# Cross-attention: exponentials read from PSUM sixteen to a step, with their row sums accumulated, and the scores made in two halves

## The chip, the cores and the metric

The kernel runs on one core of a Trainium2 chip. The time of a kernel is the device time of one execution in microseconds; a kernel is timed several times and its median is compared. Five engines work side by side, each through its own queue in order: TensorE (PE in the rows; PEld is its loading of weights), VectorE (DVE), ScalarE (ACT), GpSimd (POOL) and SyncE (SP), which here only issues transfers. They wait for one another through semaphores.

## The reference

One transformer block with conditioning, on 4 batches of 1024 tokens of width 256, 16 heads of 64, and a context of 64 tokens of width 192. The part at issue is the second line:

```python
x = _attn(attn_in, attn_in, sa_wq, sa_wkv, sa_wo, sa_bo) + x        # self-attention
x = _attn(cross_in, ctx_n, ca_wq, ca_wkv, ca_wo, ca_bo) + x         # cross-attention
h = gelu(ffn_in @ ff_w1 + ff_b1); x = h @ ff_w2 + ff_b2 + x

def _attn(xq, ctx, wq, wkv, wo, bo):
    q = rope(heads(xq @ wq)); k, v = heads(split(ctx @ wkv)); k = rope(k)
    a = softmax(q k^T * DH ** -0.5)
    return (a v) @ wo + bo
```

## The kernel before

The program goes through phases one after the other: a start (first normalisation, and the keys and values of the context, which go to memory as `k_ctx` and `v_ctx`), the self-attention, a projection (`po`), the cross-attention (`ca`), a projection (`pc`) and the feed-forward part. The change is in `phase_cross_attention` alone.

There a step t (0 to 31) is one batch and one pair of heads: 1024 tokens of queries against 64 keys for each of the two heads. The loop `for t in range(-3, PAIRS + 3)` is written out in each engine's queue, and the engines work on different steps at a time. The order of an engine's work is the order of the code; there is no scheduler.

- `queries(t + 3, i)`: TensorE makes the queries of step t + 3 into `ca_work` (PSUM), in two halves of 512 tokens, each of six products (high and low parts of weights and inputs).
- `raw_rows`: ScalarE copies a half to `ca_q_rows` (line 1514). SP then swaps even and odd rows by two transfers into `ca_q_swapped` (line 1413).
- `cosine`: VectorE multiplies the half in PSUM by the cosine into `ca_q_rope` (line 1549). GpSimd multiplies the swapped rows by the sine (line 1441) and adds them to `ca_q_rope` (line 1445).
- `score(t)`: TensorE makes 8 x 128 columns of scores, in PSUM, two banks (line 1468). They can be overwritten by step t + 1 when they have been read.
- Softmax before: VectorE takes the maximum of each row and head (line 1559), subtracts it into `ca_probs` (line 1565), ScalarE takes the exponential in place (line 1522), VectorE sums it (line 1572) and takes the reciprocal (line 1574), and GpSimd multiplies by it (line 1436).
- `turn`: TensorE transposes the probabilities into `ca_turned` (PSUM); ScalarE rounds them to `ca_p_hi` (line 1527), VectorE takes the rest `ca_p_lo` (line 1578); `outputs` multiplies both with the values (line 1488), ScalarE copies the result to `ca_o_sb` (line 1534) and SP stores it.

Every fourth step a new set of query weights is loaded (`weights`) and split into `ca_w_hi` (line 1508) and `ca_w_lo` (line 1542). `load(t)` brings a step's keys and values in four transfers, `next_weights.load` the weights of the projection behind this phase (1 MB and a bias). `after(engine, counter, t, n)` waits until the n-th event of step t has happened, `done` does the same where step t exists.

Of the kernel before, what the change touches and what calls it, by code (L numbers as in the profile page):

```python
# [1328 lines left out]
def phase_cross_attention(nc, io, keep, sem, k_dram, v_dram, o_dram, next_weights):  # L1329

    with ExitStack() as ctx:
# [14 lines left out]
        row_max = several("row_max", 2, [P, KT, 2], F32)  # L1346
        sums = several("sums", 2, [P, KT, 2], F32)
# [15 lines left out]
        s_sin, s_rope, s_score, s_max, s_shift, s_exp, s_total, s_recip, s_norm, s_turn, s_phi, s_plo, s_pv, s_o = (  # L1363
            Counter(sem(f"ca_{n}"), 1) for n in ("sin", "rope", "score", "max", "shift", "exp", "total", "recip", "norm",
# [16 lines left out]
        with nc.Block() as block:  # L1381
            @block.sync
            def _(sp):
# [19 lines left out]
                weights(1)  # L1403
                sp.wait_ge(s_zero, 2 * RING)
                for t in range(3):
                    load(t)
                next_weights.load(sp)
                for t in steps:
                    if real(t + 2):
                        wait(s_evac, t + 2, 2)  # L1410
                        wait(s_rope, t, 1)
                        for par in range(2):
                            sp.dma_start(z_swap[t % 2][par:P:2], z[t % 2][1 - par:P:2]).then_inc(s_swap[t % 2].sem, 16)
                    if real(t - 3):
# [33 lines left out]
            def _(pe):  # L1448
# [14 lines left out]
                def score(t):  # L1463
                    after(pe, s_kv[t % RING], t // RING, 4)
                    after(pe, s_rope, t, 1)
                    done(pe, s_shift, t - 1, 1)
                    for qt in range(KT):
                        mm = nc.tensor.matmul(scores[:, qt].rearrange("p h m -> p (h m)"), q[t % 4][:, qt * P:(qt + 1) * P],
                                              k[t % RING][:], start=True, stop=True)
                    mm.then_inc(s_score.sem, 1)  # L1470
# [20 lines left out]
                for t in steps:  # L1491
                    if real(t):
                        score(t)
                    if real(t + 3):
                        queries(t + 3, 0)
                    if real(t - 2):
                        outputs(t - 2)
                    if real(t - 1):
                        turn(t - 1)
                    if real(t + 3):  # L1500
                        queries(t + 3, 1)

            @block.scalar
            def _(act):
# [34 lines left out]
            def _(dve):  # L1539
# [5 lines left out]
                def cosine(t, i):  # L1545
                    after(dve, s_evac, t, i + 1)
                    if i == 0:
                        done(dve, s_score, t - 4, 1)
                    nc.vector.tensor_tensor(q[t % 4][:, halves[i]], work[:, halves[i]], cos[:, halves[i]], ALU.mult) \
                      .then_inc(s_cos.sem, 1)  # L1550

                dve.wait_ge(s_in, 32)
                low_w(0)
                for t in steps:
                    u = t % 2
                    if real(t):
                        after(dve, s_score, t, 1)
                        done(dve, s_shift, t - 2, 1)
                        nc.vector.tensor_reduce(by_row(row_max[u]), segments(scores), AX.X, ALU.max).then_inc(s_max.sem, 1)
                    if real(t + 2):  # L1560
                        cosine(t + 2, 1)
                    if real(t):
                        after(dve, s_max, t, 1)
                        done(dve, s_turn, t - 2, 1)
                        nc.vector.tensor_tensor(segments(probs[u]), segments(scores), spread(row_max[u]), ALU.subtract) \
                          .then_inc(s_shift.sem, 1)
                    if real(t + 3):
                        cosine(t + 3, 0)
                    if real(t):
                        after(dve, s_exp, t, 1)  # L1570
                        done(dve, s_norm, t - 2, 1)
                        nc.vector.tensor_reduce(by_row(sums[u]), segments(probs[u]), AX.X, ALU.add).then_inc(s_total.sem, 1)
                        after(dve, s_total, t, 1)
                        nc.vector.reciprocal(by_row(sums[u]), by_row(sums[u])).then_inc(s_recip.sem, 1)
                    if real(t - 1):
                        after(dve, s_phi, t - 1, 1)
                        done(dve, s_pv, t - 3, 1)
                        nc.vector.tensor_tensor(p_lo[(t - 1) % 2][:], turned[:], as_f32(p_hi[(t - 1) % 2][:]), ALU.subtract) \
                          .then_inc(s_plo.sem, 1)
# [258 lines left out]
```

## Time and profile before

| | |
|---|---|
| three timed runs | 2361.28 us median, 2355.34 to 2364.29 |
| profiled execution, its own time | 2355.79 us |
| its span, first to last instruction | 2354.0 us |
| TensorE busy | 92% of the span |
| GpSimd busy | 73% |
| VectorE busy | 64% |
| ScalarE busy | 47% |
| first and last maximum of the cross-attention | start at 1805.5 and 2014.3 us |

The rows come from the profiled execution and its times are compared with that execution's own. Busy shares are averages over all phases; what bounds one phase is read in its own stretch. In a row, `out<-in` names the tiles, and in square brackets stands how long the engine was idle before and what ended it.

### The profile page before, as it was taken

How to read it: one execution, taken by the hardware profiler on the slowest of the kernel's cores; microseconds unless marked ns; L12 is line 12 of the kernel's file. 1: busy time of each engine (PE TensorE's matmuls, PEld its weight loads, DVE VectorE, ACT ScalarE, POOL GpSimd, SP SyncE). 2: the span in 40 equal slices, each digit the busy share in tenths (PEclk: the TensorE clock that was granted, in tenths of full speed). 3: DMA queues.
4: the chain of work that ended last, by engine and by line, in shares of the span. 5: the costliest groups of instructions: out<-in, count | busy, mean ns of one | idle time of the engine just before them, and what ended most of it. 6: DMA issues, size and time to landing. Idle time of an engine off the chain costs nothing. (4 is left out here: it accounts for less than half of the span.)

```text
span 2354.0 us, 34988 instructions
## 1 busy us (share of the span) xinstructions
PE 2172.8 (92%) x13356; PEld 1443.3 (61%) x13356; DVE 1517.6 (64%) x1749; ACT 1108.1 (47%) x1115; POOL 1723.1 (73%) x784
## 2 busy tenths in 40 slices
PE   5489999999999999999999999997695999597998
PEld 4245555555555555555555555553694888597888
DVE  5476767666676667666766676671694999596322
ACT  4234544454445444544454445443343566344544
POOL 8248888898889888988888888897355999353111
PEclk9689999999999999999999999998897999898999
DMA  4411211211121112112211121111642554541000
GB/s 140 152 59 45 86 51 64 82 63 46 64 73 63 55 63 82 56 49 74 69 55 64 58 79 54 55 37 37 223 163 100 180 173 168 189 162 36 18 27 27
DMA packets 127991, 196.62 MB, mean 84 GB/s; under 512 B 37040, under 2 KB 92080, under 8 KB 123504
## 3 DMA queue, kind: packets, MB, share of 16 engines
q1 hardware_dynamic: 127856, 194.77, 24.4%
q8 instruction: 90, 1.47, 0.3%
q14 instruction: 45, 0.37, 0.1%
HBM read 95.64 MB, written 47.71 MB: 61 GB/s over the span
## 5 line engine op out<-in xcount | busy, mean ns | idle before, releaser
L1128 POOL TENSOR_TENSOR sums<-sums,probs 128x1024 f32<-128x1024 f32 x384 | 990.9, 2580 | 174.0 <-ACT probs L925 149.0
L1016 DVE TENSOR_REDUCE maxima<-tops 128x2 f32<-128x1024 f32 x505 | 618.8, 1225 | 471.5 <-PE tops L861 468.7
L925 ACT ACTIVATE probs<-scores 128x2048 f32<-128x2048 f32 x256 | 480.5, 1877 | 506.1 <-PE scores L882 506.1
L896 PE MATMUL o_ps<-probs,v_tokens 128*64 128x512 f32 x2048 | 492.5, 602 | 0.0
L896 PEld LDWEIGHTS o_ps<-probs,v_tokens 128*64 128x64 f32 x2048 | 129.9, 136 | 251.3 <-issue 251.0
L861 PE MATMUL tops<-k_hi,q_hi 64*128 64x512 f32 x1010 | 227.7, 447 | 8.0 <-DVE maxima L1016 7.2
L878 PE MATMUL scores<-q_hi,k_hi 64*128 64x512 f32 x1024 | 202.4, 391 | 3.5 <-DVE maxima L1016 3.0
L878 PE MATMUL scores<-q_hi,k_lo 64*128 64x512 f32 x1024 | 202.4, 391 | 0.0
L878 PE MATMUL scores<-q_lo,k_hi 64*128 64x512 f32 x1024 | 201.5, 389 | 0.0
L1123 POOL TENSOR_TENSOR sums<-probs 128x1024 f32<-128x1024 f32 x64 | 154.5, 2414 | 13.2 <-ACT probs L925 13.2
L882 PE MATMUL scores<-neg_max,fold_ones 64*128 64x512 f32 x1024 | 160.8, 391 | 0.0
L861 PEld LDWEIGHTS tops<-k_hi,q_hi 64*128 64x128 f32 x1010 | 95.3, 185 | 87.7 <-issue 44.2
L811 PE MATMUL work<-xt_hi,wqk_hi 128*128 128x512 f32 x256 | 117.4, 459 | 30.1 <-DVE wqk_lo L1057 20.0
L1647 POOL TENSOR_TENSOR ff_x_bias<-x_rows,ff_bias 128x256 f32<-128x256 f32 x32 | 27.8, 900 | 159.1 <-DVE ff_out_sb L1724 152.9
L811 PEld LDWEIGHTS work<-xt_hi,wqk_hi 128*128 128x128 f32 x256 | 49.6, 194 | 137.4 <-issue 94.3
L1715 DVE TENSOR_TENSOR ff_h_lo<-ff_hidden,ff_h_hi 128x512 fp32r<-128x512 f32 x64 | 44.3, 692 | 133.2 <-ACT ff_h_hi L1663 133.2
L1116 POOL TENSOR_TENSOR k_rotated<-k_rotated,sin 128x1024 f32<-128x1024 f32 x32 | 105.5, 3297 | 13.2 <-DMA k_rotated<-k_rows 13.2
L882 PEld LDWEIGHTS scores<-neg_max,fold_ones 64*128 64x128 f32 x1024 | 97.1, 186 | 21.5
L878 PEld LDWEIGHTS scores<-q_lo,k_hi 64*128 64x128 f32 x1024 | 96.5, 184 | 21.9
L878 PEld LDWEIGHTS scores<-q_hi,k_lo 64*128 64x128 f32 x1024 | 96.3, 184 | 22.1
L878 PEld LDWEIGHTS scores<-q_hi,k_hi 64*128 64x128 f32 x1024 | 96.8, 185 | 19.6 <-ACT probs L925 3.8
L1116 POOL TENSOR_TENSOR q_rotated<-q_rotated,sin 128x1024 f32<-128x1024 f32 x32 | 76.2, 2382 | 41.8 <-DMA q_rotated<-q_rows 41.8
(188 smaller groups left out, 4730.5 us busy)
## 6 DMA issues: line engine op xcount, KB each, us to landing
q_rotated<-q_rows SPq DMA_DIRECT2D x64, 256.0 KB, 2.3
k_rotated<-k_rows SPq DMA_DIRECT2D x64, 256.0 KB, 2.6
divisor<-inv_d SPq DMA_DIRECT2D x64, 256.0 KB, 3.9
o_self<-o_raw SPq DMA_DIRECT2D x32, 512.0 KB, 2.9
po_o_raw<-o_self SPq DMA_DIRECT2D x16, 1024.0 KB, 4.8
ca_q_swapped<-ca_q_rows SPq DMA_DIRECT2D x64, 256.0 KB, 2.4
o_cross<-ca_o_sb SPq DMA_DIRECT2D x32, 512.0 KB, 3.1
pc_o_raw<-o_cross SPq DMA_DIRECT2D x16, 1024.0 KB, 4.8
```

Source lines behind the costliest of these rows:

```text
L811: mm = nc.tensor.matmul(work[:], w[:, k, zz], x[:, k, first:first + HALF], start=(m == 0), stop=(m == len(steps) - 1))
L861: mm = nc.tensor.matmul(scan_bank(p, n)[:, h], q_hi[pu][head[h], qt * P:(qt + 1) * P], k_hi[pu][head[h], half(j)], start=True, stop=True)
L878: nc.tensor.matmul(scores[:, j, h], k[head[h], keys], q[head[h], half(hf)], start=(m == 0), stop=False)
L882: mm = nc.tensor.matmul(scores[:, j, h], fold[head[h]], neg[hf][head[h]], start=False, stop=True)
L896: mm = nc.tensor.matmul(o_ps[head[h]], tokens[:, 2 * kp + j, dims], probs[s % 2][:, j, h], start=(s % 4 == 0 and j == 0), stop=(s % 4 == 3 ...
L925: nc.scalar.activation(probs[s % 2][:], scores[:], ACT.Exp, scale=SCALE).then_inc(s_exp.sem, 1)
L1016: nc.vector.tensor_reduce(maxima[:, qt // 4, j, :, qt % 4:qt % 4 + 1], scan_bank(p, n), AX.X, ALU.max) \
L1116: nc.gpsimd.tensor_tensor(z_rot[n][:], z_rot[n][:], sin[:], ALU.mult).then_inc(s_sin.sem, 1)
L1123: nc.gpsimd.tensor_tensor(sums[hf][:], probs[s % 2][:, 0], probs[s % 2][:, 1], ALU.add) \
L1128: nc.gpsimd.tensor_tensor(sums[hf][:], sums[hf][:], probs[s % 2][:, j], ALU.add) \
L1647: nc.gpsimd.tensor_tensor(x_bias[:, j], src, bias_row[:], ALU.add).then_inc(s_xb.sem, 1)
L1715: nc.vector.tensor_tensor(h_lo[:, i % ring], hidden[:, i % ring], as_f32(h_hi[:, i % ring]), ALU.subtract).then_inc(s_lo.sem, 1)
```

## The change

The maximum is not subtracted any more. VectorE takes it for one half of the scores (four of the eight query tiles, one PSUM bank), multiplies it by minus the scale into a small tile `ca_bias`, and ScalarE takes the exponentials out of PSUM, one for each query tile and head (16 of 128 rows x 64 columns), with scale and bias, and lets the engine accumulate each row's sum into `ca_sums` as it goes. The subtraction and the sum on VectorE go away. The rounding of the transposed probabilities moves from ScalarE to VectorE. The scores are made in two halves, with the first half of the next queries between them. At the phase's start SP issues its transfers in another order, and the next phase's weights are loaded at step 2.

The core of the diff (counters and the renamed calls of `done` are left out):

```diff
@@ SP @@
                 weights(0)
                 ...
-                weights(1)
                 sp.wait_ge(s_zero, 2 * RING)
-                for t in range(3):
-                    load(t)
-                next_weights.load(sp)
+                load(0)
                 for t in steps:
+                    if t == 2:
+                        next_weights.load(sp)
                     if real(t + 2):
                         ...
+                    if t == -2:
+                        weights(1)
+                    if t in (-2, -1):
+                        load(t + 3)
@@ TensorE @@
-                def score(t):
-                    after(pe, s_kv[t % RING], t // RING, 4)
-                    after(pe, s_rope, t, 1)
-                    done(pe, s_shift, t - 1, 1)
-                    for qt in range(KT):
+                def score(t, part):
+                    if part == 0:
+                        after(pe, s_kv[t % RING], t // RING, 4)
+                        after(pe, s_rope, t, 1)
+                    done(pe, s_exp, t - 1, part + 1)
+                    for qt in range(part * KT // 2, (part + 1) * KT // 2):
                 ...
                     if real(t):
-                        score(t)
+                        score(t, 0)
                     if real(t + 3):
                         queries(t + 3, 0)
+                    if real(t):
+                        score(t, 1)
@@ ScalarE @@
                     if real(t):
-                        after(act, s_shift, t, 1)
-                        nc.scalar.activation(flat(probs[t % 2]), flat(probs[t % 2]), ACT.Exp, scale=SCALE) \
-                          .then_inc(s_exp.sem, 1)
-                    if real(t - 1):
-                        after(act, s_turn, t - 1, 1)
-                        done(act, s_pv, t - 3, 1)
-                        nc.scalar.activation(p_hi[(t - 1) % 2][:], turned[:], ACT.Copy).then_inc(s_phi.sem, 1)
+                        done(act, s_turn, t - 2, 1)
+                        done(act, s_norm, t - 2, 1)
+                        u = t % 2
+                        for part in range(2):
+                            after(act, s_bias, t, part + 1)
+                            for qt in range(part * KT // 2, (part + 1) * KT // 2):
+                                for h in range(2):
+                                    one = slice(h, h + 1)
+                                    last = nc.scalar.activation(probs[u][:, qt, h], scores[:, qt, h], ACT.Exp, scale=SCALE,
+                                                                bias=bias[u][:, qt, one], accum_out=sums[u][:, qt, one])
+                            last.then_inc(s_exp.sem, 1)
@@ VectorE @@
+                def top(t, part):
+                    u, half = t % 2, slice(part * KT // 2, (part + 1) * KT // 2)
+                    after(dve, s_score, t, part + 1)
+                    done(dve, s_exp, t - 2, part + 1)
+                    nc.vector.tensor_reduce(row_max[u][:, half].rearrange("p a h -> p (a h)"),
+                                            scores[:, half].rearrange("p a h m -> p (a h) m"), AX.X, ALU.max) \
+                      .then_inc(s_max.sem, 1)
+                    after(dve, s_max, t, part + 1)
+                    nc.vector.tensor_scalar(bias[u][:, half].rearrange("p a h -> p (a h)"),
+                                            row_max[u][:, half].rearrange("p a h -> p (a h)"), -SCALE, None, ALU.mult) \
+                      .then_inc(s_bias.sem, 1)
                 ...
                     if real(t):
-                        after(dve, s_score, t, 1)
-                        done(dve, s_shift, t - 2, 1)
-                        nc.vector.tensor_reduce(by_row(row_max[u]), segments(scores), AX.X, ALU.max).then_inc(s_max.sem, 1)
+                        top(t, 0)
+                        top(t, 1)
                     if real(t + 2):
                         cosine(t + 2, 1)
-                    if real(t):
-                        after(dve, s_max, t, 1)
-                        done(dve, s_turn, t - 2, 1)
-                        nc.vector.tensor_tensor(segments(probs[u]), segments(scores), spread(row_max[u]), ALU.subtract) \
-                          .then_inc(s_shift.sem, 1)
                     if real(t + 3):
                         cosine(t + 3, 0)
+                    if real(t - 1):
+                        after(dve, s_turn, t - 1, 1)
+                        done(dve, s_pv, t - 3, 1)
+                        nc.vector.tensor_copy(p_hi[(t - 1) % 2][:], turned[:]).then_inc(s_phi.sem, 1)
+                        after(dve, s_phi, t - 1, 1)
+                        nc.vector.tensor_tensor(p_lo[(t - 1) % 2][:], turned[:], as_f32(p_hi[(t - 1) % 2][:]),
+                                                ALU.subtract).then_inc(s_plo.sem, 1)
                     if real(t):
-                        after(dve, s_exp, t, 1)
-                        done(dve, s_norm, t - 2, 1)
-                        nc.vector.tensor_reduce(by_row(sums[u]), segments(probs[u]), AX.X, ALU.add).then_inc(s_total.sem, 1)
-                        after(dve, s_total, t, 1)
+                        after(dve, s_exp, t, 2)
                         nc.vector.reciprocal(by_row(sums[u]), by_row(sums[u])).then_inc(s_recip.sem, 1)
                 ...
```

One step in the middle of the loop, in ScalarE's queue before (a name with s_ca_ is the semaphore that an instruction waits for):

```order
L1514 ACTIVATE ca_q_rows<-ca_work 128x512 [waits s_ca_swap0,s_ca_proj]
L1522 ACTIVATE ca_probs<-ca_probs 128x1024 [waits s_ca_shift]
L1527 ACTIVATE ca_p_hi<-ca_turned 128x1024 [waits s_ca_pv,s_ca_turn]
L1514 ACTIVATE ca_q_rows<-ca_work 128x512 [waits s_ca_proj]
L1534 ACTIVATE ca_o_sb<-ca_o_ps 128x1024 [waits s_ca_store1,s_ca_pv]
```

And the same step now:

```order
L1522 ACTIVATE ca_q_rows<-ca_work 128x512 [waits s_ca_swap0,s_ca_proj]
L1537 ACTIVATE ca_probs,ca_sums<-ca_scores,ca_bias 128x64 [waits s_ca_bias,s_ca_norm,s_ca_turn]
L1537 ACTIVATE ca_probs,ca_sums<-ca_scores,ca_bias 128x64 x7
L1537 ACTIVATE ca_probs,ca_sums<-ca_scores,ca_bias 128x64 [waits s_ca_bias]
L1537 ACTIVATE ca_probs,ca_sums<-ca_scores,ca_bias 128x64 x7
L1522 ACTIVATE ca_q_rows<-ca_work 128x512 [waits s_ca_proj]
L1546 ACTIVATE ca_o_sb<-ca_o_ps 128x1024 [waits s_ca_store1,s_ca_pv]
```

The exponential over the whole tile has become sixteen in two groups, each group behind its own half of the bias; the rounding to `ca_p_hi` is gone from between it and the second `ca_q_rows`.

The same step in VectorE's queue before:

```order
L1559 TENSOR_REDUCE ca_row_max<-ca_scores 128x16 [waits s_ca_shift,s_ca_score]
L1549 TENSOR_TENSOR ca_q_rope<-ca_work,ca_cos 128x512 [waits s_ca_evac]
L1565 TENSOR_TENSOR ca_probs<-ca_scores,ca_row_max 128x1024 [waits s_ca_turn,s_ca_max]
L1549 TENSOR_TENSOR ca_q_rope<-ca_work,ca_cos 128x512 [waits s_ca_score,s_ca_evac]
L1572 TENSOR_REDUCE ca_sums<-ca_probs 128x16 [waits s_ca_norm,s_ca_exp]
L1574 RECIPROCAL ca_sums<-ca_sums 128x16 [waits s_ca_total]
L1578 TENSOR_TENSOR ca_p_lo<-ca_turned,ca_p_hi 128x1024 [waits s_ca_pv,s_ca_phi]
```

And now:

```order
L1568 TENSOR_REDUCE ca_row_max<-ca_scores 128x8 [waits s_ca_exp,s_ca_score]
L1572 TENSOR_SCALAR ca_bias<-ca_row_max 128x8 [waits s_ca_max]
L1568 TENSOR_REDUCE ca_row_max<-ca_scores 128x8 [waits s_ca_exp,s_ca_score]
L1572 TENSOR_SCALAR ca_bias<-ca_row_max 128x8 [waits s_ca_max]
L1561 TENSOR_TENSOR ca_q_rope<-ca_work,ca_cos 128x512 [waits s_ca_evac]
L1561 TENSOR_TENSOR ca_q_rope<-ca_work,ca_cos 128x512 [waits s_ca_score,s_ca_evac]
L1590 CAST ca_p_hi<-ca_turned 128x1024 [waits s_ca_pv,s_ca_turn]
L1592 TENSOR_TENSOR ca_p_lo<-ca_turned,ca_p_hi 128x1024 [waits s_ca_phi]
L1596 RECIPROCAL ca_sums<-ca_sums 128x16 [waits s_ca_exp]
```

The maximum has become two with a small multiplication behind each, subtraction and sum are gone, and the rounding (CAST) stands in front of `ca_p_lo`, both ahead of the reciprocal.

SP's queue at the start of the phase before, from the third step's keys to the second set of swaps:

```order
L1396 DMA ca_keys<-k_ctx 64x64
L1397 DMA ca_values<-v_ctx 64x2x64
L1396 DMA ca_keys<-k_ctx 64x64
L1397 DMA ca_values<-v_ctx 64x2x64
L156 DMA pc_w_raw<-in_ca_wo 128x8x256
L156 DMA pc_bias<-in_ca_bo 128x256
L1413 DMA ca_q_swapped<-ca_q_rows 64x1024 [waits s_ca_evac]
L1413 DMA ca_q_swapped<-ca_q_rows 64x1024
L1413 DMA ca_q_swapped<-ca_q_rows 64x1024 [waits s_ca_evac]
L1413 DMA ca_q_swapped<-ca_q_rows 64x1024
L1390 DMA ca_w_raw<-in_w_cross 128x256 [waits s_ca_wlo]
```

And now, from the first step's keys to the second swap:

```order
L1398 DMA ca_keys<-k_ctx 64x64 [waits s_ca_zero]
L1399 DMA ca_values<-v_ctx 64x2x64
L1398 DMA ca_keys<-k_ctx 64x64
L1399 DMA ca_values<-v_ctx 64x2x64
L1414 DMA ca_q_swapped<-ca_q_rows 64x1024 [waits s_ca_evac]
L1414 DMA ca_q_swapped<-ca_q_rows 64x1024
L1392 DMA ca_w_raw<-in_w_cross 128x256 [waits s_ca_wlo]
L1398 DMA ca_keys<-k_ctx 64x64
L1399 DMA ca_values<-v_ctx 64x2x64
L1398 DMA ca_keys<-k_ctx 64x64
L1399 DMA ca_values<-v_ctx 64x2x64
L1414 DMA ca_q_swapped<-ca_q_rows 64x1024 [waits s_ca_evac]
```

The first swap had twelve transfers of keys and values and the next phase's weights ahead of it; now it has four transfers of keys and values, and the second set of query weights comes behind it.

## Rows read from the trace of the kernel before

**Rows 1.** The page: busy us, share of the span and instructions of each engine.

```profile
PE 2172.8 (92%) x13356; PEld 1443.3 (61%) x13356; DVE 1517.6 (64%) x1749; ACT 1108.1 (47%) x1115; POOL 1723.1 (73%) x784
```

**Rows 2.** The scores tile: ns min/median/max of one, first and last start.

```profile
L1559 DVE TENSOR_REDUCE ca_row_max<-ca_scores x32: 1162/1211/1225, 1805.5 to 2014.3; 128x16 f32<-128x1024 f32 x32
```

**Rows 3.** Windows: stretch, length, busy us of each engine, granted clock, DMA.

```profile
1780.00:1803.00 23.00, 11.88 (x41) 8.76 (x42) 4.22 (x7) 3.78 (x7) 5.91 (x3) 0.72 0.38 121
1900.00:1950.00 50.00, 50.00 (x307) 43.85 (x307) 45.58 (x54) 29.37 (x38) 49.06 (x23) 1.00 0.53 184
2015.00:2032.00 17.00, 8.68 (x33) 6.22 (x31) 5.53 (x6) 5.84 (x6) 2.21 (x2) 0.80 0.26 92
```

**Rows 4.** Lines, 1820 to 2000 us, GpSimd: busy us, mean ns, idle before.

```profile
L1441 POOL TENSOR_TENSOR ca_q_swapped<-ca_q_swapped,ca_sin 128x1024 f32<-128x1024 f32 x27 | 64.8, 2398 | 2.3 <-DMA ca_q_swapped<-ca_q_rows 1.8
L1445 POOL TENSOR_TENSOR ca_q_rope<-ca_q_rope,ca_q_swapped 128x1024 f32<-128x1024 f32 x27 | 64.2, 2377 | 2.1
...
L1436 POOL TENSOR_TENSOR ca_probs<-ca_probs,ca_sums 128x1024 f32<-128x1024 f32 x26 | 50.8, 1953 | 0.0
```

**Rows 5.** Lines, 1820 to 2000 us, VectorE.

```profile
L1549 DVE TENSOR_TENSOR ca_q_rope<-ca_work,ca_cos 128x512 f32<-128x512 f32 x53 | 36.0, 680 | 0.0
L1572 DVE TENSOR_REDUCE ca_sums<-ca_probs 128x16 f32<-128x1024 f32 x27 | 32.9, 1220 | 14.3 <-ACT ca_probs L1522 14.3
L1565 DVE TENSOR_TENSOR ca_probs<-ca_scores,ca_row_max 128x1024 f32<-128x1024 f32 x27 | 32.8, 1214 | 0.0
...
L1578 DVE TENSOR_TENSOR ca_p_lo<-ca_turned,ca_p_hi 128x1024 fp32r<-128x1024 f32 x26 | 30.2, 1161 | 0.0
...
L1574 DVE RECIPROCAL ca_sums<-ca_sums 128x16 f32<-128x16 f32 x27 | 6.8, 253 | 0.9
```

**Rows 6.** Lines 501 and 181: tensor_scalar on VectorE, ns min/median/max.

```profile
L501 DVE TENSOR_SCALAR n_var_eps<-n_moments x8: 170/170/353, 6.6 to 59.0; 128x4 f32<-128x4 f32 x8
...
L181 DVE TENSOR_SCALAR pc_ln_xn<-x_rows,pc_ln_moments,pc_ln_rstd x32: 406/826/837, 2063.1 to 2148.0; 128x256 f32 x24, 128x256 f32<-128x256 f32 x8
```

**Rows 7.** Lines by shape, whole span, ScalarE: busy us, mean ns, idle before.

```profile
L1659 ACT ACTIVATE ff_hidden<-ff_h_ps,ff_b 128x512 f32<-128x512 f32 x64 | 44.1, 690 | 92.5 <-PE ff_h_ps L1676 92.4
...
L1514 ACT ACTIVATE ca_q_rows<-ca_work 128x512 f32<-128x512 f32 x64 | 38.1, 596 | 69.0 <-PE ca_work L1459 61.3 <-DMA ca_q_swapped<-ca_q_rows 7.3
...
L1522 ACT ACTIVATE ca_probs<-ca_probs 128x1024 f32<-128x1024 f32 x32 | 34.0, 1061 | 44.6 <-DVE ca_probs L1565 44.6
...
L1534 ACT ACTIVATE ca_o_sb<-ca_o_ps 128x1024 f32<-128x1024 f32 x32 | 32.7, 1022 | 3.3 <-PE ca_o_ps L1488 3.3
L1527 ACT ACTIVATE ca_p_hi<-ca_turned 128x1024 fp32r<-128x1024 f32 x32 | 32.3, 1009 | 4.8 <-PE ca_turned L1476 4.8
```

**Rows 8.** Timeline of ScalarE in a step: start us, us, operation.

```profile
1897.78 0.60 ACT L1514 ACTIVATE ca_q_rows<-ca_work 128x512 f32<-128x512 f32 x1
1898.27 1.02 ACT L1534 ACTIVATE ca_o_sb<-ca_o_ps 128x1024 f32<-128x1024 f32 x1
```

**Rows 9.** Timeline of ScalarE in the next projection, two pointer operands.

```profile
2108.10 0.77 ACT L212 ACTIVATE xt_hi<-pc_ln_turned,mod_c,mod_a 128x512 f32 x1
2108.76 0.78 ACT L210 ACTIVATE pc_ln_y<-pc_ln_turned,mod_c,mod_a 128x512 f32<-128x512 f32 x1
```

**Rows 10.** Timelines of GpSimd, ScalarE and SP at the phase's start.

```profile
1797.02 2.34 POOL L1441 TENSOR_TENSOR ca_q_swapped<-ca_q_swapped,ca_sin 128x1024 f32<-128x1024 f32 x1 [19.07 <-DMA ca_q_swapped<-ca_q_rows]
...
1785.69 0.60 ACT L1514 ACTIVATE ca_q_rows<-ca_work 128x512 f32<-128x512 f32 x1 [1.18 <-PE ca_work L1459]
...
1789.26 0.41 ACT L1508 ACTIVATE ca_w_hi<-ca_w_raw 128x256 fp32r<-128x256 f32 x1
...
1788.21 0.60 SPq L1397 DMA_DIRECT2D ca_values<-v_ctx  x1
...
1790.18 3.04 SPq L1413 DMA_DIRECT2D ca_q_swapped<-ca_q_rows  x4
```

**Rows 11.** The swapped tile: its transfers.

```profile
DMA to landing us min/median/max: 2.2/2.4/6.1
```

More of the change, by code:

```diff
@@ L1346, in phase_cross_attention @@
         row_max = several("row_max", 2, [P, KT, 2], F32)
+        bias = several("bias", 2, [P, KT, 2], F32)
         sums = several("sums", 2, [P, KT, 2], F32)
@@ L1362, in phase_cross_attention @@
         s_kv = [Counter(sem(f"ca_kv{b}"), 4, 16) for b in range(RING)]
-        s_sin, s_rope, s_score, s_max, s_shift, s_exp, s_total, s_recip, s_norm, s_turn, s_phi, s_plo, s_pv, s_o = (
-            Counter(sem(f"ca_{n}"), 1) for n in ("sin", "rope", "score", "max", "shift", "exp", "total", "recip", "norm",
+        s_score, s_max, s_bias, s_exp = (Counter(sem(f"ca_{n}"), 2) for n in ("score", "max", "bias", "exp"))
+        s_sin, s_rope, s_recip, s_norm, s_turn, s_phi, s_plo, s_pv, s_o = (
+            Counter(sem(f"ca_{n}"), 1) for n in ("sin", "rope", "recip", "norm",
                                                  "turn", "phi", "plo", "pv", "o"))
@@ L1547, in cosine @@
                     if i == 0:
-                        done(dve, s_score, t - 4, 1)
+                        done(dve, s_score, t - 4, 2)
                     nc.vector.tensor_tensor(q[t % 4][:, halves[i]], work[:, halves[i]], cos[:, halves[i]], ALU.mult) \
                       .then_inc(s_cos.sem, 1)
+                def top(t, part):
[9 more added lines that the diff above has]
+                      .then_inc(s_bias.sem, 1)
                 dve.wait_ge(s_in, 32)
@@ L1556, in _ @@
                     if real(t):
-                        after(dve, s_score, t, 1)
-                        done(dve, s_shift, t - 2, 1)
-                        nc.vector.tensor_reduce(by_row(row_max[u]), segments(scores), AX.X, ALU.max).then_inc(s_max.sem, 1)
+                        top(t, 0)
+                        top(t, 1)
                     if real(t + 2):
                         cosine(t + 2, 1)
-                    if real(t):
-                        after(dve, s_max, t, 1)
-                        done(dve, s_turn, t - 2, 1)
-                        nc.vector.tensor_tensor(segments(probs[u]), segments(scores), spread(row_max[u]), ALU.subtract) \
-                          .then_inc(s_shift.sem, 1)
                     if real(t + 3):
                         cosine(t + 3, 0)
+                    if real(t - 1):
[5 more added lines that the diff above has]
+                                                ALU.subtract).then_inc(s_plo.sem, 1)
                     if real(t):
-                        after(dve, s_exp, t, 1)
-                        done(dve, s_norm, t - 2, 1)
-                        nc.vector.tensor_reduce(by_row(sums[u]), segments(probs[u]), AX.X, ALU.add).then_inc(s_total.sem, 1)
-                        after(dve, s_total, t, 1)
+                        after(dve, s_exp, t, 2)
                         nc.vector.reciprocal(by_row(sums[u]), by_row(sums[u])).then_inc(s_recip.sem, 1)
[L1575 to L1579, printed above, removed]
                     if (t + 2) % B == 0 and real(t + 2 + B):
```

## The prediction

> **What bounds the kernel now.** I read the page's totals first: TensorE is busy 92% of the span, GpSimd 73%, VectorE 64%, ScalarE 47% [rows 1]. These are averages over phases with different limits, and the change touches one phase. The row of the first reduction of the scores says where that is: 32 of them (one a step) start between 1805.5 and 2014.3 us, so a step takes (2014.3 - 1805.5)/31 = 6.74 us and the whole loop is about 9% of the span [rows 2]. The windows then show what is full in it: between 1900 and 1950 us TensorE has no idle time, GpSimd is busy 49.06 of 50 us, VectorE 45.58, ScalarE 29.37, at a granted clock of 1.00, the 2.4 GHz level [rows 3]. Two engines are at their limit at once. GpSimd's three operations of a step have means of 2398, 2377 and 1953 ns, 6.73 us together, and in the 27 steps between 1820 and 2000 us it idled 2.3, 2.1 and 0.0 us in front of them [rows 4]. So no step can become shorter than about 6.7 us: the change removes nothing from TensorE (the same matmuls in another order) and nothing from GpSimd. Time can only be won at the loop's two ends, where the windows are not full: before 1803 us TensorE works 11.88 of 23 us, and after 2015 us 8.68 of 17 us [rows 3].
>
> **The change, part by part.**
>
> *VectorE.* It loses the subtraction (1214 ns) and the sum (1220 ns), and gets the rounding of the probabilities, whose nearest row is the subtraction p_lo from the same PSUM tile, 1161 ns [rows 5]. The maximum over 1024 columns (1211 ns, [rows 2]) becomes two over 512; the cosine product over 512 columns has 680 ns, and I take that for each. Two multiplications over 8 elements come in. The sum for a step, with 0.08 us of each operation under the next: maxima 2 x 0.60, multiplications 2 x 0.17, waits on its own results 4 x 0.04, cosines 2 x 0.60, rounding 1.08, p_lo 1.08, reciprocal 0.25: 5.3 us instead of some 6.1 (45.58 of 50 us of a 6.74 us step, [rows 3]). It now waits for the second half of the scores, but with 1.4 us to spare in a step; I cost this at nothing. The cover is thin: rounding, p_lo and reciprocal of one step lie one behind the other between the transposes and the next normalisation.
>
> *The small multiplication* (bias) is bounded from below by the tensor_scalar over 4 elements, 170 ns, and from above by the same row's worst, 353 ns [rows 6]. Neither uses up the 1.4 us. I take 0.17.
>
> *ScalarE* is where the change is decided. It loses the exponential over 1024 columns (1061 ns) and the rounding (1009 ns) and gets sixteen exponentials over 64 columns, each with its own bias column and a sum written out [rows 7]. What stays costs by start-to-start times: q_rows to o_sb 0.49 us (twice a step [rows 8]), o_sb 1.02 less the 0.11 that lies under the next [rows 7, 9], and a quarter of w_hi (0.1, [rows 10]): 2.0 us a step. One exponential: 512 columns cost 596 ns without a pointer operand, 690 with one (the bias of the Gelu) [rows 7] and 775 with two [rows 9]; so a pointer adds 0.09 us. From 512 to 1024 columns the time grows by 0.83 ns a column (596 and 1022 ns, [rows 7]), so 64 columns with one pointer take 690 - 448 x 0.83 = 318 ns. Back to back, an operation starts about 0.11 us before the one in front of it ends (0.77 us long, 0.66 to the next [rows 9]), so 0.21 us from start to start. Writing the sum out appears nowhere in this trace. From below it is nothing: 16 x 0.21 + 2.0 = 5.4 us, less than a step. From above, the sum waits until the exponential has ended (the 0.11 us of overlap is lost) and then costs the fixed part of an operation, 596 - 512 x 0.83 = 0.17 us, so 0.21 + 0.28 = 0.49: 16 x 0.49 + 2.0 = 9.8 us. The nearest rows are operations without a pointer, which follow one another 0.06 us later than their columns alone would make them (0.49 - 512 x 0.83, [rows 8]); handing a sum over has no columns, but a read and a write, so I take it twice, 0.13: an exponential costs 0.34 us, sixteen 5.44, the step 5.44 + 2.0 = 7.44 us. ScalarE becomes the bound, and the step grows by 7.44 - 6.74 = 0.70 us; over 31 steps that is **+21.7 us**. Behind the exponentials in its queue stand the second q_rows of a step and o_sb; the first of these feeds the swap and GpSimd, so GpSimd will wait where it never waited.
>
> The Trainium skill (ScalarE: Activation LUTs, What ACT_TABLE_LOAD costs) gives an ACTIVATE with a pointer bias as 280 ns + 0.833 ns a column, with 93 ns of overlap back to back. The trace agrees on the pointer (690 ns against 706 by the page). By the page alone an exponential is 0.24 us, sixteen make 3.8 and the step would stay at 6.7; it gives no price for the accumulated sum, on which all of this turns.
>
> *The order of the loads.* Before, SP issues weights, the keys and values of three steps (12 transfers at 0.6 us [rows 10]) and the next phase's weights before the first swap. The q_rows of step 0 are ready at 1785.69 + 0.60 = 1786.3, but the swap is issued at 1790.18 and GpSimd's first product starts at 1797.02 [rows 10]. From then on GpSimd runs without a gap [rows 4], so its start sets the loop's. After, only step 0's keys and values stand ahead of that swap, 2.4 us of issuing that end long before the q_rows are there. The swap goes at 1786.4, its second half 0.6 later, and lands after the median 2.4 us, at 1789.4: 7.6 us earlier. If it landed after the longest 6.1 us, the gain would be 3.9 [rows 11]. I take **-7.5 us**. The second set of weights, moved behind the swap, is covered: its rounding ran at 1789.26 [rows 10], behind step 1's q_rows, and may now run a microsecond later, while the first scores wait for GpSimd until 1794. What was pushed back, the next phase's 1 MB, goes out ahead of step 4's swap and can hold it for up to 6.1 - 2.4 = 3.7 us; with ScalarE as the bound GpSimd has about 0.7 us a step to make that up. I take +1.
>
> *The tail.* In the last step nothing hides the softmax. Before: maximum 1.21, subtraction 1.21, exponential 1.06, sum 1.22, 4.7 us [rows 2, 5, 7]. After: half a maximum and the bias 0.85, sixteen exponentials 5.44, and the rounding 0.15 longer on VectorE: 6.4 us. **+1.7 us**.
>
> **The sum** is 21.7 - 7.5 + 1 + 1.7 = +17 us. It is made against the profiled execution's own 2355.8 us (span 2354.0), which gives 2373. That execution lies 5.5 us under the median of the three timed runs, 2361.3, and near their lowest; against the median I forecast **2378 us**, 0.7% slower.
>
> **The rivals.** *The sums cost next to nothing*, and this one ends on the other side. If an exponential with its sum costs at most (6.7 - 2.0)/16 = 0.29 us, ScalarE fits under GpSimd, the step stays at 6.7 and only the ends count: -7.5 + 1 = -6.5 us, 2355 against the median (no change by my bound). For it: every pair of ScalarE operations in this trace overlaps by 0.1 us. Against it: none of them hands a sum over, and 0.08 us is all there is for it.
>
> *The sum waits for its exponential to end.* At 0.42 to 0.49 us the step is 8.7 to 9.8 us: +61 to +96, and with the start (-6.5) and a tail longer by 3 to 4, 2419 to 2455 against the median. For it: a sum over 64 columns isn't known until the last has passed. Against it: nothing here shows such a drain on ScalarE.
>
> *VectorE's small multiplication is caught behind GpSimd.* TensorE's scores wait for it through the exponentials, twice a step. The tensor_scalar of the normalisation is 406 ns at best and 826 at its median [rows 6]. If each of the 64 waited on average half of one GpSimd operation (1.1 us), VectorE's step would be 5.3 + 2.2 = 7.5 us, and with the start 31 x 0.76 - 6.5 = +17, 2378, the forecast's time by another way; it decides from a wait of 0.7 us each. Against it stands the 353 ns of the small one [rows 6]. The Trainium skill (SBUF — State Buffer, Who interferes with whom) says that a tensor_scalar in a 2-port mode fully blocks behind a GpSimd instruction. By that rule the price is the 1.1 us above; the trace agrees for the large one and not for the small one.
>
> *Still faster than the loads alone*: with fewer VectorE accesses GpSimd might shorten its 6.73 us; it would need another 5 us over the loop to pass 0.5%, and no row shows it.
>
> **How the numbers follow.** Forecast 0.45 (exponential 0.30 to 0.41 us), cheap sums 0.30, sums that wait 0.15, VectorE behind GpSimd 0.10. I can tell a change of more than 0.5%, 11.8 us, from none. The forecast's lower quarter lies under that bound (below 0.33 us an exponential), all of the cheap sums but a sixth (0.05, faster), and a part of the VectorE case: same 0.40, faster 0.05, slower 0.55. The range runs from 2348 (cheap sums on an execution as fast as the profiled one, 2355.8 - 7.5) to 2425 (0.43 us an exponential). Outside it I leave about 0.05 below and 0.13 above. The likeliest case alone spans 2357 to 2414.
>
> **What would show it.** Right: ScalarE busy nearly all of a step, exponentials 0.34 us apart, GpSimd waiting for the swap some 0.7 us a step, first product on GpSimd near 1789.5, reductions 7.4 us apart. Wrong: exponentials under 0.29 us apart and GpSimd still without a gap (cheap sums); VectorE's multiplications at 1 us; or a first product near 1797, which would take the gain at the start away.

## The result and the profile after

The changed kernel took 2389.7 us (median of 4 runs) against 2360.1 for the kernel before in the same session: ratio 1.0126, 95% interval 1.0100 to 1.0151, so slower by more than 0.5%. The forecast was 2378 us in a range of 2348 to 2425. The time lies in the range; the way to it was another one.

The first view answers to [rows 3]: windows of the kernel after, with each engine's busy time.

```profile
1780.00:1803.00 23.00, 18.29 (x79) 14.12 (x80) 9.63 (x16) 9.79 (x41) 13.95 (x6) 0.91 0.27 93
1900.00:1950.00 50.00, 45.43 (x265) 38.88 (x264) 42.15 (x55) 41.91 (x213) 40.86 (x19) 0.97 0.44 151
2015.00:2032.00 17.00, 14.89 (x89) 12.22 (x88) 16.30 (x23) 15.69 (x83) 15.25 (x8) 1.00 0.50 174
```

In the middle no engine is full any more: TensorE fell from 50.00 to 45.43 us of 50, GpSimd from 49.06 to 40.86, and ScalarE, the forecast's bound, is busy 41.91. So the step is set by handovers (one engine waiting for what another makes), not by one engine's work. GpSimd's sine product, one a step, accounts for the whole difference (tile view, ns min/median/max, first and last start; then its first one in the timeline):

```profile
L1446 POOL TENSOR_TENSOR ca_q_swapped<-ca_q_swapped,ca_sin x32: 2342/2388/2447, 1788.8 to 2032.2; 128x1024 f32<-128x1024 f32 x32
```

```profile
1788.82 2.36 POOL L1446 TENSOR_TENSOR ca_q_swapped<-ca_q_swapped,ca_sin 128x1024 f32<-128x1024 f32 x1 [12.16 <-DMA ca_q_swapped<-ca_q_rows]
```

Before, the first started at 1797.02 [rows 10] and the last at 2003.9. The start came 8.2 us sooner (6.9 of them less waiting for the swap, 12.16 against 19.07; the rest was there ahead of the phase). From first to last it is 243.4 us in place of 206.9, or 7.85 us a step in place of 6.67: +36.5. From the last to the end of the span, 352.2 in place of 350.1: +2.1. Together +30.4, which is the difference of the two spans (2384.4 and 2354.0).

Where the 36.5 us went shows in three lists between 1820 and 2000 us, now 22 steps in place of 27: GpSimd's lines (to [rows 4]), VectorE's (to [rows 5]) and the longest waits.

```profile
L1450 POOL TENSOR_TENSOR ca_q_rope<-ca_q_rope,ca_q_swapped 128x1024 f32<-128x1024 f32 x22 | 52.6, 2389 | 9.6 <-DVE ca_q_rope L1561 8.5
L1446 POOL TENSOR_TENSOR ca_q_swapped<-ca_q_swapped,ca_sin 128x1024 f32<-128x1024 f32 x22 | 52.5, 2387 | 17.4 <-DMA ca_q_swapped<-ca_q_rows 16.9
L1441 POOL TENSOR_TENSOR ca_probs<-ca_probs,ca_sums 128x1024 f32<-128x1024 f32 x23 | 44.2, 1921 | 7.7 <-DVE ca_sums L1596 7.7
```

```profile
L1572 DVE TENSOR_SCALAR ca_bias<-ca_row_max 128x8 f32<-128x8 f32 x44 | 38.1, 865 | 1.5
L1568 DVE TENSOR_REDUCE ca_row_max<-ca_scores 128x8 f32<-128x512 f32 x44 | 29.4, 668 | 11.4 <-PE ca_scores L1474 11.4
...
L1554 DVE TENSOR_TENSOR ca_w_lo<-ca_w_raw,ca_w_hi 128x256 fp32r<-128x256 f32 x5 | 7.9, 1590 | 6.0 <-ACT ca_w_hi L1516 6.0
```

```profile
ACT ca_probs L1537 <- DVE ca_bias L1572: 24.2, 14, 4.0
PEld ca_work L1464 <- DVE ca_q_rope L1561: 19.3, 9, 3.4
```

GpSimd's operations are as long as before, but it idles 34.7 us in front of them (before: 4.4). The multiplication over 8 elements, costed at 0.17 us, takes 0.865 on the mean, and ScalarE waits for its result most of all. The timelines of VectorE and GpSimd side by side say why:

```profile
1890.95 1.43 DVE L1572 TENSOR_SCALAR ca_bias<-ca_row_max 128x8 f32<-128x8 f32 x1
1892.30 0.68 DVE L1568 TENSOR_REDUCE ca_row_max<-ca_scores 128x8 f32<-128x512 f32 x1
1893.01 2.33 DVE L1572 TENSOR_SCALAR ca_bias<-ca_row_max 128x8 f32<-128x8 f32 x1
...
1901.71 0.17 DVE L1572 TENSOR_SCALAR ca_bias<-ca_row_max 128x8 f32<-128x8 f32 x1
```

```profile
1890.45 1.91 POOL L1441 TENSOR_TENSOR ca_probs<-ca_probs,ca_sums 128x1024 f32<-128x1024 f32 x1 [0.68 <-DVE ca_sums L1596]
1892.95 2.37 POOL L1446 TENSOR_TENSOR ca_q_swapped<-ca_q_swapped,ca_sin 128x1024 f32<-128x1024 f32 x1 [0.59 <-DMA ca_q_swapped<-ca_q_rows]
1896.08 2.39 POOL L1450 TENSOR_TENSOR ca_q_rope<-ca_q_rope,ca_q_swapped 128x1024 f32<-128x1024 f32 x1 [0.76 <-DVE ca_q_rope L1561]
1899.16 1.91 POOL L1441 TENSOR_TENSOR ca_probs<-ca_probs,ca_sums 128x1024 f32<-128x1024 f32 x1 [0.69 <-DVE ca_sums L1596]
1901.97 2.40 POOL L1446 TENSOR_TENSOR ca_q_swapped<-ca_q_swapped,ca_sin 128x1024 f32<-128x1024 f32 x1 [0.91 <-DMA ca_q_swapped<-ca_q_rows]
```

The first multiplication ends at 1890.95 + 1.43 = 1892.38, GpSimd's normalisation at 1892.36; the second at 1895.34, the sine product at 1895.32. The one at 1901.71, between two operations of GpSimd, takes 0.17. The held-up multiplications of this execution all end 0.02 to 0.03 us after an operation of GpSimd. The late one at 1893.01 holds ScalarE's second half of exponentials until 1895.37 and with it the q_rows, the swap and the next sine product, which starts 9.02 us after the one before it.

The forecast's own term is read on ScalarE's timeline:

```profile
1901.51 0.30 ACT L1537 ACTIVATE ca_probs<-ca_scores,ca_bias 128x64 f32<-128x64 f32 x1
1901.71 0.20 ACT L1537 ACTIVATION_READ_ACCUMULATOR ca_probs<-ca_scores,ca_bias 128x1 f32 x1
1901.80 0.31 ACT L1537 ACTIVATE ca_probs<-ca_scores,ca_bias 128x64 f32<-128x64 f32 x1
```

An exponential takes 0.20 us from its start to that of the operation behind it, and handing over its sum, an instruction of its own, 0.09: 0.29 us, not 0.34. Sixteen make 4.64, and with the 2.0 us that the forecast has for the rest ScalarE needs 6.64 us a step (an estimate): just under GpSimd's 6.73.

### The profile page after: what moved, and what is told of

It is laid out like the page before. It is cut to its first block and busy times, and to the rows that moved or that the text cites. A ratio compares the mean times of both kernels' runs of the same rounds, so it can differ in the third digit from the quotient of the medians.

```text
span 2384.4 us, 35982 instructions
## 1 busy us (share of the span) xinstructions
PE 2183.8 (92%) x13356; PEld 1447.7 (61%) x13356; DVE 1545.8 (65%) x1813; ACT 1196.3 (50%) x2075; POOL 1723.6 (72%) x784
## 5 line engine op out<-in xcount | busy, mean ns | idle before, releaser
L1537 ACT ACTIVATE ca_probs<-ca_scores,ca_bias 128x64 f32<-128x64 f32 x512 | 152.3, 355 | 30.2 <-DVE ca_bias L1572 30.0
L1537 ACT ACTIVATION_READ_ACCUMULATOR ca_probs<-ca_scores,ca_bias 128x1 f32 x512 | 125.8, 249 | 0.0
```

What stands on the lines that cost most here:

```text
L1537: last = nc.scalar.activation(probs[u][:, qt, h], scores[:, qt, h], ACT.Exp, scale=SCALE, bias=bias[u][:, qt, one], accum_out=sums[u][:, q ...
```

## The experiments

"Loop" is the time from the first to the last sine product in the profiled execution, and what it makes per step; in the kernel before it is 206.9 us, 6.67 a step. It belongs to that one execution and not to the median: e6's took some 14 us more than its median, e3's 7 and e9's 5 more, e12's 8 less; the others are within some 4 us of theirs.

| kernel | median us | ratio to before (95%) | loop, step us |
|---|---|---|---|
| after | 2389.7 | 1.0126 (1.0100–1.0151) | 243.4, 7.85 |
| e1 no multiplication | 2374.0 | 1.0069 (1.0055–1.0082) | 228.5, 7.37 |
| e2 multiplication with PSUM operand | 2369.7 | 1.0056 (1.0040–1.0072) | 224.2, 7.23 |
| e3 before, new load order | 2352.5 | 0.9981 (0.9971–0.9991) | 213.7, 6.89 |
| e4 after, old load order | 2399.5 | 1.0187 (1.0171–1.0203) | 252.8, 8.15 |
| e5 e1, low part on GpSimd | 2362.4 | 1.0022 (1.0011–1.0032) | 216.4, 6.98 |
| e6 after, low part on GpSimd | 2368.9 | 1.0049 (1.0033–1.0066) | 234.8, 7.58 |
| e7 e5, rounding on ScalarE | 2387.1 | 1.0120 (1.0103–1.0137) | 237.4, 7.66 |
| e8 e5, in one piece | 2460.1 | 1.0437 (1.0420–1.0454) | 305.7, 9.86 |
| e9 e1, low part between the maxima | 2359.5 | 1.0012 (0.9998–1.0026) | 215.9, 6.96 |
| e10 e9, next weights late | 2359.2 | 1.0008 (0.9994–1.0023) | 216.6, 6.99 |
| e11 e3, next weights late | 2351.8 | 0.9975 (0.9964–0.9987) | 209.8, 6.77 |
| e12 after, low part between the maxima | 2388.1 | 1.0122 (1.0097–1.0148) | 235.7, 7.60 |

The theory: VectorE's operations on SBUF tiles alone are held up until GpSimd's running operation ends, and their lateness goes round the loop. The rival: ScalarE's exponentials bound the step, as forecast.

**e1, no multiplication.** The maximum writes its negative into the bias tile; the scale moves to q_rows and the cosine product.

```
-  nc.vector.tensor_reduce(row_max[u][:, half]..., scores[:, half]..., AX.X, ALU.max)
-  nc.vector.tensor_scalar(bias[u][:, half]..., row_max[u][:, half]..., -SCALE, None, ALU.mult)
+  nc.vector.tensor_reduce(bias[u][:, half]..., scores[:, half]..., AX.X, ALU.max, negate=True)
```

> The changed kernel without its small multiplications: the maximum writes its negative straight into the bias tile, and the scale sits in the evacuation and the cosine multiplication (same count and shapes). Full computation. If the multiplications, which wait out GpSimd's instructions (0.87 us each on the mean, 1.73 us a step), are what the change lost by: VectorE falls back under 6 us of work a step, the step comes back from about 8.0 to about 6.7 us, and with the earlier start of about 7 us the time is about 2353 us, 0.997 of the kernel before. If ScalarE's sixteen exponentials bound it, as the prediction had it (step 7.44 us): about 2375 us, 1.007 of before. If the waits between the halves themselves cost it: it stays at about 2390 us.

At 2374 us it sits on the rival's number, and its loop (7.37 a step) is near the forecast 7.44. But not in the rival's way: over 1900 to 1950 us ScalarE was busy 42.87 of 50. The step has two lengths: most are 6.7 to 7.8 us, and about every fourth is 8.2 to 11.2. Timelines of ScalarE, VectorE and GpSimd around the longest:

```profile
1911.18 0.54 ACT L1516 ACTIVATE ca_w_hi<-ca_w_raw 128x256 fp32r<-128x256 f32 x1
1911.73 0.60 ACT L1522 ACTIVATE ca_q_rows<-ca_work 128x512 f32<-128x512 f32 x1
1914.57 0.32 ACT L1537 ACTIVATE ca_probs<-ca_scores,ca_bias 128x64 f32<-128x64 f32 x1 [2.24 <-DVE ca_bias L1568]
```

```profile
1911.75 2.10 DVE L1554 TENSOR_TENSOR ca_w_lo<-ca_w_raw,ca_w_hi 128x256 fp32r<-128x256 f32 x1 [1.04 <-ACT ca_w_hi L1516]
1913.77 1.27 DVE L1568 TENSOR_REDUCE ca_bias<-ca_scores 128x8 f32<-128x512 f32 x2
```

```profile
1911.65 1.92 POOL L1441 TENSOR_TENSOR ca_probs<-ca_probs,ca_sums 128x1024 f32<-128x1024 f32 x1
...
1919.78 1.91 POOL L1441 TENSOR_TENSOR ca_probs<-ca_probs,ca_sums 128x1024 f32<-128x1024 f32 x1 [1.24 <-DVE ca_sums L1592]
1924.94 2.38 POOL L1446 TENSOR_TENSOR ca_q_swapped<-ca_q_swapped,ca_sin 128x1024 f32<-128x1024 f32 x1 [3.25 <-DMA ca_q_swapped<-ca_q_rows]
```

Every fourth step new weights are split. ScalarE, fuller than before, rounds them (w_hi) late; VectorE waits 1.04 us for that, then makes the low part (w_lo) while GpSimd runs: 2.10 us instead of some 0.5. The two maxima stand behind it, ScalarE idles 2.24 us, and GpSimd later 1.24 and 3.25. This second loss neither theory had foreseen.

**e2, the multiplication with a PSUM operand.** Same place and count.

```
-  nc.vector.tensor_scalar(bias..., row_max..., -SCALE, None, ALU.mult)
+  nc.vector.scalar_tensor_tensor(bias..., row_max..., -SCALE, scores[:, half]...[:, :, 0], ALU.mult, ALU.bypass)
```

> The changed kernel with its small multiplications in the same place and number, but written as a form with a second operand that is read from PSUM (its value is not used). If what costs is that two SBUF-only operands make the instruction wait out GpSimd: the multiplication takes 0.15 to 0.3 us without any close to GpSimd's ends, the step is about 6.8 us and the time about 2355 us, 0.998 of before. If one more instruction with a wait of its own between maximum and exponentials is the cost, whatever its operands: 0.7 us or more in place, and about 2390 us, 1.012 of before.

The multiplication, in the tile view, never took more than 166 ns:

```profile
L1572 DVE SCALAR_TENSOR_TENSOR ca_bias<-ca_row_max,ca_scores x64: 161/161/166, 1803.0 to 2030.4; 128x8 f32<-128x8 f32 x64
```

2369.7 us: the instruction and its wait are not the cost, its form is. Instruction and operand were changed together, so which of the two frees it was not tried. The time stays above the 2355 expected; in the trace w_lo still takes up to 2.25 us ahead of the maxima, as in e1, but no run took that away from e2.

**e3 and e4, the load order alone.** e3 is the kernel before with the new order of loads (the SP part of the diff alone); e4 the changed kernel with the old one.

> The kernel before with nothing but the new order of the loads on SP's queue. By the prediction's term for the load order the first sine multiplication of GpSimd starts about 6.9 us sooner against the start of the phase, its steps stay at 6.74 us, and the time is about 2353 us, 0.997 of before. If the early start is given back (by the late load of the next weights, or because the steps catch up with another limit): 2360 us, 1.000.

> The changed kernel with the loads of before, all at the head of SP's queue. If the load order is worth its 6.9 us at the start whatever the step is: about 2397 us, 1.0155 of before. If it was worth nothing in the changed kernel, whose steps are longer: 2390 us, 1.0125 of before.

In e3 GpSimd waited 11.86 us for the first swap in place of 19.07, so the start gained 7.2 us, but the profiled loop took 6.8 us more (waits for the swap). That execution was the second slowest of eleven; the ratio 0.9981 stands for 4.5 us: a gain, part of it given back. In the changed kernel the order is worth more than expected, 1.0187 against 1.0126 in another session, some 14 us, because e4's loop is longer too (8.15 a step). Its multiplications were held up for longer, 1.00 us on the mean of all 64 against 0.84 in the changed kernel; why the order of the loads does that was not tried.

**e5 and e6, the low part on GpSimd**, between normalisation and sine product, without and with the multiplications.

```
+  # GpSimd, step t with (t + 1) % B == 0, behind the normalisation
+  after(pool, s_whi, hp, 1)
+  nc.gpsimd.tensor_tensor(w_lo[hp % 2][:], w_raw[:], as_f32(w_hi[hp % 2][:]), ALU.subtract)
-  low_w((t + 2) // B + 1)        # VectorE
```

> The kernel of the first experiment (no small multiplication), and besides the low part of the next weights, which VectorE makes in every fourth step, made by GpSimd between its normalisation and its sine multiplication. In that experiment GpSimd goes at 6.67 us a step and loses 2 to 4.5 us in every fourth, where VectorE waits 1.3 us for the weights that ScalarE rounds late and then 1.2 us for GpSimd, ahead of the two maxima. If that is what is left of the loss: the long steps go, GpSimd gets 0.55 us more in every fourth step, the mean step is about 6.85 us and the time about 2355 us, 0.998 of before. If ScalarE's sixteen exponentials bound the step on the mean (7.44 us as predicted): it stays at 2374 us, 1.007.

> The changed kernel, small multiplications kept, with only the low part of the weights moved to GpSimd as in the run beside it. If the two waits of VectorE for GpSimd add up: 2390 less about 18 us, 2372 us, 1.006 of before. If the small multiplications alone set the step (VectorE blocked 1.7 us in each): about 2388 us, 1.012.

e5 fell by 12 us to 2362.4, with the engines full again (1900 to 1950 us):

```profile
1900.00:1950.00 50.00, 49.26 (x301) 42.37 (x301) 36.00 (x50) 48.73 (x253) 48.50 (x24) 1.00 0.49 167
```

The rival as forecast is out: all sixteen exponentials are there and the step is 6.98 us, not 7.44. ScalarE is nearly full all the same (48.73 of 50 us), so that it takes a small part of what is left is not ruled out. Of the 7 us missed, GpSimd's low part took 0.74 a time and not 0.55, and it still waits a little for the swap. e6, with the multiplications, fell by 21 us, as far as if the losses added up; but its steps go two ways in the profiled execution, the slowest of its seven. Windows of 50 us, and the multiplication in each:

```profile
1830.00:1880.00 50.00, 40.64 (x242) 34.44 (x241) 49.41 (x53) 41.43 (x210) 39.38 (x20) 1.00 0.39 132
1930.00:1980.00 50.00, 49.22 (x302) 42.53 (x301) 44.45 (x65) 48.45 (x252) 48.41 (x24) 1.00 0.50 168
```

```profile
L1577 DVE TENSOR_SCALAR ca_bias<-ca_row_max 128x8 f32<-128x8 f32 x11 | 20.8, 1889 | 0.4
```

```profile
L1577 DVE TENSOR_SCALAR ca_bias<-ca_row_max 128x8 f32<-128x8 f32 x14 | 8.4, 603 | 0.5
```

At first the multiplications start 0.1 to 0.7 us after an operation of GpSimd has begun, take 1889 ns on the mean, and VectorE is full (49.41 of 50); later they start nearer its end (0.2 to 1.3 us before it), take 603 ns, and the loop runs nearly as in e5. So the price depends on where the two engines stand to each other.

**e7, the rounding back on ScalarE** (the kernel before's line, with its wait, ahead of the second q_rows).

> The kernel with the low part on GpSimd and no small multiplication, and the rounding of the probabilities put back on ScalarE, where the kernel before has it (about 0.95 us from its start to the next). If ScalarE is now just full (16 times 0.29 us and 2.0 us, 6.65 a step): its step grows to 7.6 us and the time to about 2379 us, 1.009 of before. If ScalarE has room: about 2355 us, as its neighbour without this edit.

+25 us over e5, as expected from a full ScalarE (48.97 of 50 us busy, 7.66 a step): the rounding had to leave it.

**e8, one piece.** One maximum, scores behind all exponentials of the step before.

```
-  score(t, 0); queries(t + 3, 0); score(t, 1)
+  score(t); queries(t + 3, 0)
```

> The kernel with the low part on GpSimd and no small multiplication, with scores, maximum and exponentials in one piece in place of two halves. If the halves matter: from ScalarE's last exponential to the next first one there are 1.05 us of scores and 1.27 us of maximum, with handovers about 2.6 us, against 1.9 us of other work on ScalarE, so the step is about 7.3 us and the time about 2370 us, 1.005 of before. If they don't: about 2355 us, as its neighbour in halves.

+98 us, far more than expected. The timeline of TensorE:

```profile
1907.66 2.70 PE L1478 MATMUL ca_scores<-ca_keys,ca_q_rope 128*128 128x128 f32 x16 [1.83 <-ACT ca_probs L1539]
1910.01 0.78 PE L1469 MATMUL ca_work<-xt_hi,ca_w_hi 128*128 128x512 f32 x1
```

The scores tile is held until the last exponential has read it, and the queries stand behind the scores on TensorE. I had left out that ScalarE's first q_rows, ahead of the exponentials in its queue, waits for those queries: 3.48 us in that step. After TensorE's idle time its granted clock was 0.64 between 1907.7 and 1912.4 us, down to the 1.2 GHz level for part of it, against 1.00 before the wait.

**e9 and e12, the low part on VectorE between the two maxima**, one step later, without and with the multiplications; **e10 and e11, the next weights late** (loaded at step 29 in place of step 2), on e9 and on e3.

> The kernel of the first experiment (no small multiplication) with the low part of the weights still made by VectorE, but one step later, between the two maxima, where VectorE idles 1.4 us in the kernel with the low part on GpSimd and where ScalarE's rounded weights have long been there. If it was the late rounding that put VectorE behind GpSimd ahead of both maxima: the long steps go without GpSimd's 0.74 us in every fourth step (about 5.5 us in all), and the time is about 2357 us, 1.000 of before. If it is caught behind GpSimd there too, up to 2.4 us with 1.4 us of room: 2364 us or more, 1.003. If the steps stay long whatever is done to the weights: 2374 us.

> The changed kernel, small multiplications kept, with only the low part of the weights moved between the two maxima one step later. If the late low part is as large a loss there as without the multiplications (12 us and more): 2369 us, 1.005 of before, as with the low part on GpSimd. If the multiplications, which now stand on both sides of it, hold the step up by themselves: 2385 us, 1.012.

> As its neighbour, with the next phase's weights loaded near the end of the phase in place of step 2, where their load stands ahead of the swap of step 4 on SP's queue (GpSimd idles 1.2 to 1.6 us there in the kernels with the new load order). If that stall is lost for good: 1.3 us less than its neighbour, about 2356 us. If the phase makes up for it: the same.

> The kernel before with the new load order, and the next phase's weights loaded near the end of the phase. The kernel before with the new order alone took 0.9981 of before; if the stall at step 4 is lost for good there too, this takes about 0.9975 of before, 2351 us; if not, the same 0.9981.

e9 took 2359.5, 14.5 us less than e1 by nothing but the place of seven operations: where VectorE idles anyway, being held up costs little (of the six between two maxima three still took about 2 us). e12 gained nothing: with the multiplications on both sides VectorE has no such room. So the two losses don't add up in general; each uses the slack that the other needs. e10 and e11 differ from their neighbours by 0.0004 and 0.0006, within the intervals: the term for the late next weights is not settled. e11 has the lowest time here, though not apart from e3, and beats both kernels, with the old softmax.

## Why the prediction was right in number and wrong in cause

- **The bounds** were read rightly: TensorE and GpSimd fill the step, and no version came below 6.67 us a step. Time was to be won at the start alone.
- **The step that failed** is *the small multiplication*: "Neither uses up the 1.4 us. I take 0.17." It measured 0.865 us on the mean, 2.33 at worst. The rows of the tensor_scalar over 4 elements (170 to 353 ns, [rows 6]) did not bound it. GpSimd was busy there as well, 48.13 of 54 us between 6 and 60 us, but with other and shorter operations of about 1.3 us; five of the eight rows ran beside one of them. Three of these five took 170 to 172 ns; the other two are the long ones, and the one of 328 ns ended 0.03 us after GpSimd's operation, which was the sign to see. In the loop every multiplication that began well inside a product of GpSimd was held up; why some ran through at 6 to 60 us was not tried. The rival on VectorE named the hold-up, and its point of decision (0.7 us each) was passed; it got a chance of 0.10. It expected a full VectorE, though, and VectorE was busy 42.15 of 50 us: the lateness cost, not the sum of its work. By the Trainium skill (SBUF — State Buffer, Who interferes with whom) a tensor_scalar in a 2-port mode blocks fully behind a GpSimd instruction that came first, a tensor_tensor with both inputs in SBUF contends with it too, and a reduction never does. In this loop the trace agrees for all three: 0.17 to 2.33 us, 0.43 to 2.16 us, and 0.63 to 0.69 for the maximum. Below this list stand a row of [rows 6] that ran through and the one of 328 ns, with GpSimd beside them.
- **The price of an exponential** was mis-sized: 0.13 us for the sum's handover, measured 0.09; 0.34 for the whole, measured 0.29, the very border of the cheap sums. +21.7 us for ScalarE was not there; e5 and e9 run at 6.96 to 6.98 a step with it.
- **What the sum left out**: the low part of the weights. Between 1820 and 2000 us it took 0.58 us on the mean before and 1.59 after. It is worth 12 to 15 us once the multiplications are gone (e1 to e5 and e9).
- So a loop longer by 36.5 us through late handovers stands in the place of +21.7 through ScalarE, and the number came out within 12 us. That is luck: the two terms have nothing to do with each other.
- **"GpSimd will wait"** held in size: forecast 0.7 us a step for the swap, measured 16.9 us in 22 steps, 0.77; but the q_rows were late behind late exponentials, not behind long ones.
- **The start**: 7.5 us sooner forecast, 6.9 measured. **The late next weights**: +1 forecast, not settled by e10 and e11. **The tail**: +1.7 forecast, 2.1 measured from the last sine product to the end of the span. **VectorE's work** of 5.3 us without stalls fits e5's 36.00 of 50 us (5.0 a step of 6.98), which lacks the two multiplications.

The two rows over 4 elements, from the trace before, and then GpSimd at the same times (x3 and x4 are operations in a row; the last of the four ends at 40.72 + 4.84 = 45.56 us, the row at 45.26 + 0.33 = 45.59):

```profile
35.03 0.17 DVE L501 TENSOR_SCALAR n_var_eps<-n_moments 128x4 f32<-128x4 f32 x1
...
45.26 0.33 DVE L501 TENSOR_SCALAR n_var_eps<-n_moments 128x4 f32<-128x4 f32 x1
```

```profile
33.38 6.23 POOL L354 TENSOR_SCALAR n_xn<-x_first,n_moments,n_rstd 128x256 f32<-128x256 f32 x3
...
40.72 4.84 POOL L354 TENSOR_SCALAR n_xn<-x_first,n_moments,n_rstd 128x256 f32<-128x256 f32 x4
```

What stays open: why e4's loop is longer than the changed kernel's, and what the 7.7 us between e9 and e11 are made of: their profiled loops differ by 6.1 us, and in e9 GpSimd waited 7.5 us for swaps between 1830 and 2010 us (2.3 in e11), but no run separated that. ScalarE, busy 29.37 of 50 us before, is busy 47.74 in e9, so a third engine has hardly any room to catch up; that this is the cause is not shown.

## What to carry to other kernels

In a loop where two engines are already full, cost a new operation on a third by the time it may be held up and by who waits behind it, not by its size: take the bounding row from a stretch in which the other engines do the same work (here GpSimd was as busy, but not with the same operations), and look at what ends its longest case. If VectorE must make a small result beside a busy GpSimd, give it a form that is not held up (here a reduction that writes its negative, or an operand from PSUM), or place it where VectorE idles. And when exponentials read the scores straight out of PSUM, the tile stays taken until the last of them, so making the scores in halves is needed: e8 without them took 98 us more.

## What the runs showed of the hardware

- In the changed kernel a multiplication over 8 elements from SBUF to SBUF (a tensor_scalar) took anything from 171 to 2327 ns, the held-up ones ending 0.02 to 0.03 us after GpSimd's operation; the same as a scalar_tensor_tensor with one PSUM operand took 161 to 166 in all 64 (e2), and the reciprocal over 16 elements, though SBUF to SBUF, 241 to 255, also where it began during an operation of GpSimd (22 of 32).
- ScalarE's sum output is an instruction of its own that adds 0.09 us from start to start behind a 64-column exponential.
- Identical instructions can settle into two rhythms in one execution (e6: 8.6 us a step, later mostly 6.7 to 7.7).
